# When a two-layer kernel caches its prepared weights, and which PSUM banks its matmuls use

**Trace summary.** The page is one execution under the profiler, slowest core; times in us unless marked ns, Lnnn a source line. Parts: engine busy times, 40 slices in busy tenths (PEclk is TensorE's granted clock), DMA queues, the critical chain, the costliest instruction groups (busy, mean ns, idle before and its releaser), DMA issues.

```text
span 3792.7 us, 25453 instructions; the slowest of 8 cores (3681.2 to 3792.7 us)
## 1 busy us (share of the span) xinstructions
PE 2151.2 (57%) x9091; PEld 964.1 (25%) x9272; DVE 1210.2 (32%) x1620; ACT 714.2 (19%) x520; POOL 378.5 (10%) x336
## 2 busy tenths in 40 slices
PE   1044454515767224665565765765497555994992
PEld 0021121212223112222322332322243232432441
DVE  0145545420111335454311124444411134113114
ACT  0110000063444110000533440000402330005000
POOL 4516654000000000000000000000000000000000
PEclk9996777857888567787787877887688777886896
DMA  3567776427665554665277653677336754332332
GB/s 119 193 193 249 230 219 227 137 92 237 183 183 167 179 179 146 222 184 175 78 221 244 189 176 157 211 249 236 131 123 215 238 190 181 136 137 87 130 139 111
DMA packets 121580, 672.47 MB, mean 177 GB/s; under 512 B 14288, under 2 KB 15968, under 8 KB 96624
## 3 DMA queue, kind: packets, MB, share of 16 engines
q1 hardware_dynamic: 100080, 442.15, 36.7%
q0 software_dynamic: 19072, 195.13, 15.0%
q10 hardware_dynamic: 2304, 33.56, 2.1%
HBM read 569.03 MB, written 101.74 MB: 177 GB/s over the span
## 4 chain that ended last, share of the span: by engine, by line
DMA 44%; PE 21%; DVE 15%; ACT 11%; issue 5%; POOL 4%; DVEq 0%; SPq 0%; ACTq 0%; POOLq 0%
PE pmm L485 19%; DMA WST<-w2s 18%; DMA WST<-w1s 18%; DVE WSL L402 5%; ACT WSL L417 4%; POOL MHI L254 3%; DMA XS<-x 2%; DMA out<-OS 2%; DVE OS L765 2%; ACT HS L716 2%; ACT HS L685 2%; DMA OS<-mask 1%; ACT HT L218 1%; DVE BNST L515 1%; DVE BNST L571 1%
## 5 line engine op out<-in xcount | busy, mean ns | idle before, releaser
L485 PE MATMUL pmm<-WSL,HT 128*128 128x512 bf16 x8011 | 2021.6, 416 | 933.5 <-DVE ARAW L506 375.0
L485 PEld LDWEIGHTS pmm<-WSL,HT 128*128 128x128 bf16 x8192 | 855.9, 105 | 2089.4 <-issue 1398.2
L402 DVE TENSOR_TENSOR WSL<-WST,BTE 128x1024 bf16<-128x1024 f32 x336 | 475.0, 1422 | 610.8 <-DMA WST<-w1s 573.3
L508 DVE TENSOR_TENSOR ARAW<-pmm,BIASF 128x512 bf16<-128x512 f32 x128 | 88.3, 692 | 1102.9 <-PE pmm L485 1102.8
L417 ACT ACTIVATE WSL<-WST 128x1024 bf16<-128x1024 f32 x288 | 303.9, 1057 | 485.7 <-DMA WST<-w2s 485.2
L208 PE MATMUL ptA<-IDN,HS 128*128 128x128 bf16 x576 | 64.9, 302 | 404.2 <-ACT HS L716 231.8
L685 ACT ACT_TABLE_LOAD x16 | 20.5, 1283 | 1258.7 <-DVE XP L678 1258.5
L208 PEld LDWEIGHTS ptA<-IDN,HS 128*128 128x128 bf16 x576 | 56.8, 140 | 417.9 <-issue 417.5
L254 POOL TENSOR_TENSOR MHI<-MHI 128x1024 int32<-128x1024 int32 (+3 forms) x128 | 159.2, 1244 | 18.4
L506 DVE CAST ARAW<-pmm 128x512 bf16<-128x512 f32 x128 | 82.5, 685 | 246.0 <-PE pmm L485 245.5
L515 DVE BATCH_NORM_STATS2 BNST<-ARAW 128x6 f32<-128x512 bf16 x256 | 158.3, 681 | 6.6
(11 more groups left out here) (57 smaller groups left out, 745.2 us busy)
## 6 DMA issues: line engine op xcount, KB each, us to landing
WST<-w1s SPq DMA_DIRECT2D x336, 512.0 KB, 4.3
WST<-w2s SPq DMA_DIRECT2D x288, 512.0 KB, 4.4
XS<-x POOLq DMA_DIRECT2D x56, 1024.0 KB, 6.2
WSL<-c2m SPq DMA_DIRECT2D x28, 2048.0 KB, 7.8
WSL<-c1m SPq DMA_DIRECT2D x22, 2048.0 KB, 8.1
OS<-mask POOLq DMA_DIRECT2D x16, 2048.0 KB, 10.3
XP<-mask POOLq DMA_DIRECT2D x16, 2048.0 KB, 12.9
c2m<-WSL POOLq DMA_DIRECT2D x16, 2048.0 KB, 11.3
```

The source lines that it names most:

```text
L402: ins = v.tensor_tensor(dst, src, mk, op=OP.mult)
L485: ins = t.matmul(acc_bank(use8, nsl, tt), st_ap, mv_ap, start=(kh == 0 and j == 0), stop=(kh == 1 and j == KTS - 1))
L508: ins = v.tensor_tensor(dst, acc_bank(use8, nsl, tt), BIASF[:, nsl * 512:(nsl + 1) * 512], op=OP.add)
```

**Timings so far.**

| what | value |
|---|---|
| time, median of 2 | 3764.05 us (3759.23 to 3768.88) |
| the profiled execution's own time | 3794.24 us |
| its span, slowest core (core 6) | 3792.7 us; the eight cores 3681.2 to 3792.7 |
| PE busy | 2151.2 us (57%) |
| DVE, ACT, POOL busy | 1210.2, 714.2, 378.5 us |
| HBM read, written | 569.03 MB, 101.74 MB |
| chain that ended last, by engine | DMA 44%, PE 21%, DVE 15%, ACT 11%, issue 5%, POOL 4% |
| its two largest DMA entries | WST<-w2s 18%, WST<-w1s 18% |
| store of a slab, c2m<-WSL, issue to landing | 11.3 us (2 MB) |

**Task.**

```python
block_mask = mask.reshape(nb, 32, kb, 32).sum(axis=(1, 3)) > 0
w_masked   = weight0 * repeat32x32(block_mask)
x = x + layernorm(einsum('bsk,nk->bsn', layernorm(x), w_masked))         # layer 0
x = x + layernorm(einsum('bsi,oi->bso', layernorm(x), sign(weight1)) + bias)  # layer 1
```

**Patch.** Every slab is converted and stored in chunk 0, and read back in chunks 1 to 3 (32 conversions and 96 reads). The saved mask expansion (btea) goes, and so do the early preparations of the first four slabs of a chunk. From layer 1 of chunk 0 on, odd output groups accumulate in ptA and ptB, which otherwise hold the transposes; the transposes of the next layer then wait for the last eviction from there.

```diff
-            if layer == 1:
-                wr = 0 if sl < 3 else (1 if sl < 9 else 2)
-            else:
-                wr = 1 if sl < 6 else 2
-
-            if c <= wr:
+            if c == 0:
...
-                if c == wr:
-                    @blk.gpsimd
-                    def _(g):
-                        wt(g, ready)
...
+                @blk.gpsimd
+                def _(g):
+                    wt(g, ready)
+                    sn = "sC%d" % (su % 2)
+                    g.dma_start(cm_d[layer][sl, :, :], buf[:, :]
+                                ).then_inc(sem[sn], 16)
...
-        def acc_bank(use8, nsl, tt):
+        def acc_bank(split, nsl, tt):
+            if split and nsl % 2 == 1:
+                return (ptA if tt < 2 else ptB)[:, (tt % 2) * 512:
+                                                (tt % 2 + 1) * 512]
             return pmm[:, tt * 512:(tt + 1) * 512]
...
+            split = not (c == 0 and layer == 0)
...
+                        if split and nsl % 2 == 1 and tt == 0:
+                            wt(t, ht_mark(NT - 1))
-                        prev_use = nsl - 1
+                        prev_use = nsl - (2 if split else 1)
...
-                pre_w.append(emit_w_load_prep(c, 0, 0))
-                pre_w.append(emit_w_load_prep(c, 0, 1))
                 emit_p0_part1(c, [1, 2, 3])
-                for sl2 in (2, 3):
-                    pre_w.append(emit_w_load_prep(c, 0, sl2,
-                                                  slab_free=fwd_done(sl2 - 2)))
...
+                    if tt == 0 and prev_ev[0] is not None:
+                        pt_m = prev_ev[0].get("pt")
+                        if pt_m is not None:
+                            extra.append(pt_m)
```

More of the change, by code:

```diff
@@ L32 @@
 SEMS = ["sW0", "sW1", "sWs0", "sWs1", "sX0", "sX1", "sY0", "sY1", "sM", "sM1", "sC0", "sC1",
-        "sB", "sO", "sA", "sE0", "sE1", "sBw",
+        "sB", "sO", "sA",
         "vW", "vW2", "vMM", "vEv", "vSd", "vTr", "vTe", "vNm", "vSt", "vAs",
@@ L52, in build @@
     btd_d = nc.dram_tensor("btd", [128, 16], BF16, kind="Internal")
-    btea_d = nc.dram_tensor("btea", [8, 128, 512], BF16, kind="Internal")
     es = contextlib.ExitStack()
@@ L112, in build @@
         bte_freed = {}
-        bte_freed_p = {}
         bte_ready = {}
-        btea_w = {}
-        wst_sched = []
         def vds_edge(v, ins):
@@ L306, in _ @@
                 if nsl >= 2:
-                    wt(g, bte_freed[(0, nsl - 2)])
-                    wt(g, btea_w[nsl - 2])
+                    wt(g, bte_freed[nsl - 2])
                 bteb = BTE[nsl % 2]
@@ L321, in _, with emit_w_load_prep @@
                 res["m"] = ("sB", cnt["sB"])
[L322 to L330, removed]
+            bte_ready[nsl] = res["m"]
+        def emit_w_load_prep(c, layer, sl):
             su = state["slab_uses"]
@@ L336, in emit_w_load_prep @@
             if su >= 2:
-                free_marks.append(slab_free or slab_done.get(su - 2))
+                free_marks.append(slab_done.get(su - 2))
                 free_marks.append(cachew_use.get(su - 2))
-            if layer == 1:
-                wr = 0 if sl < 3 else (1 if sl < 9 else 2)
-            else:
-                wr = 1 if sl < 6 else 2
-            if c <= wr:
-                q_load = {}
[L347 to L361, removed]
+            if c == 0:
+                q_load = {}
+                L1B = NSL * NQ
                 @blk.sync
@@ L369, in _ @@
                         if prior >= 0:
-                            ps, pv = wst_sched[prior]
-                            s.wait_ge(sem[ps], pv)
+                            if prior >= L1B:
+                                s.wait_ge(sem["vW2"], prior - L1B + 1)
+                            else:
+                                s.wait_ge(sem["vW"], prior + 1)
                         sn = "sW%d" % (u % 2)
@@ L387, in _ @@
                             if q == 0:
-                                wt(v, bte_ready[(c, nsl)])
+                                wt(v, bte_ready[nsl])
                                 for fm in free_marks:
@@ L405, in _ @@
                         if kh == 1:
-                            bte_freed[(c, nsl)] = ("vW", cnt["vW"])
-                            bte_freed_p[nsl % 2] = ("vW", cnt["vW"])
+                            bte_freed[nsl] = ("vW", cnt["vW"])
                 else:
@@ L422, in emit_w_load_prep @@
                 ready = res["m"]
-                if c == wr:
-                    @blk.gpsimd
-                    def _(g):
-                        wt(g, ready)
[L428 to L433, removed]
+                @blk.gpsimd
[4 more added lines that the diff above has]
+                                ).then_inc(sem[sn], 16)
+                    cnt[sn] += 16
+                    cachew_use[su] = (sn, cnt[sn])
+                    cachew_data[(layer, sl)] = (sn, cnt[sn])
             else:
@@ L440, in _ @@
                         wt(s, fm)
-                    if c == wr + 1:
+                    if c == 1:
                         wt(s, cachew_data[(layer, sl)])
@@ L450, in emit_w_load_prep @@
             return ready, su
-        def acc_bank(use8, nsl, tt):
+        def acc_bank(split, nsl, tt):
+            if split and nsl % 2 == 1:
+                return (ptA if tt < 2 else ptB)[:, (tt % 2) * 512:
+                                                (tt % 2 + 1) * 512]
             return pmm[:, tt * 512:(tt + 1) * 512]
         def emit_slab_mm(c, layer, sl, ready, su, ev_at, ht_mark, site,
-                         pre_tt=None, use8=False, tr_base=0, bank_guard=None):
+                         pre_tt=None, tr_base=0, bank_guard=None):
             nsl, kh = sl // 2, sl % 2
             mm_marks = {}
+            split = not (c == 0 and layer == 0)
             interleave = pre_tt is not None and c >= 1
@@ L479, in _ @@
                         elif nsl == 0 and prev_ev[0] is not None:
-                            wt(t, prev_ev[0][tt])
+                            wt(t, prev_ev[0]["pm"][tt])
                     for j in range(KTS):
@@ L484, in _ @@
                         mv_ap = WSL[su % 2][:, j * 512:(j + 1) * 512]
-                        ins = t.matmul(acc_bank(use8, nsl, tt),
+                        ins = t.matmul(acc_bank(split, nsl, tt),
                                        st_ap, mv_ap,
@@ L505, in _ @@
                         if layer == 0:
-                            ins = v.tensor_copy(dst, acc_bank(use8, nsl, tt))
+                            ins = v.tensor_copy(dst, acc_bank(split, nsl, tt))
                         else:
-                            ins = v.tensor_tensor(dst, acc_bank(use8, nsl, tt),
+                            ins = v.tensor_tensor(dst, acc_bank(split, nsl, tt),
                                                   BIASF[:, nsl * 512:(nsl + 1) * 512],
@@ L778, in build @@
             t0 = c * TC
-            pre_w = []
             if c == 0:
@@ L823, in ht_mark @@
                     return ("vTe", _tb + 2 * tt + 2)
[L825 to L830, removed]
+                pend = emit_w_load_prep(c, layer, 0)
                 for sl in range(NSL):
                     if sl + 1 < NSL:
-                        nxt = (stash[sl] if sl < len(stash)
-                               else emit_w_load_prep(c, layer, sl + 1))
+                        nxt = emit_w_load_prep(c, layer, sl + 1)
                     ready, su = pend
@@ L847, in build @@
                         pend = nxt
-                prev_ev[0] = {tt: ev_at[(7, tt)] for tt in range(NT)}
+                if single_pt:
+                    prev_ev[0] = {"pm": {tt: ev_at[(7, tt)] for tt in range(NT)},
+                                  "pt": None}
+                else:
+                    prev_ev[0] = {"pm": {tt: ev_at[(6, tt)] for tt in range(NT)},
+                                  "pt": ev_at[(7, NT - 1)]}
                 if layer == 0:
```

**Effect.** Faster: a run takes 11.3% less time than it did.

The changed kernel takes 3339.7 us (median of 11; 10 runs of the kernel before gave 3764.05 us). The ratio is 0.8869, with a 95% interval from 0.8836 to 0.8902: 11% faster.

What follows compares the result with a forecast made beforehand. Where slabs are converted, transfers and the converting engine were taken to bound the kernel. 3793 - 521 (chunks 1, 2) - 80 (accumulators) + 140 (chunk 0) = 3332 us; median 30 us lower, about 3300 us, between 3180 and 3430 us.

Steps and rivals of the forecast that it cites:

- Main cause: In chunks 1 and 2, transfers and the converting engine bound, not the matmuls; with slabs read back: -521 us.
- Chunks 1 to 3: Chunks 1 and 2 each cost 651 us like chunk 3, -521 us; second banks in three chunks, -80 us.
- the end of chunk 0: Chunk 0 of the kernel before was put at ending at 1250 us, from 2,012 of its 2,048 matmuls.
- Second banks: At the start of chunks 1 to 3, two more slabs run meanwhile: 27 us off each, -80 us together.
- Chunk 0: Storing 32 slabs instead of 3 costs 73 us, and as much again between layer 0's mask chains: +140 us.
- the forecast price: In chunk 0, converting with a store costs 2.5 us more a slab than with few stores.
- The prediction's strongest counter-case: In chunk 0, 61 MB of added stores move at about 125 GB/s, nothing overlapping: +490 us, total 3733 us; within 2%: 0.03.
- From span to median: For the whole kernel, the median lies 30 us below the profiled execution's 3332 us, so about 3300 us.

**Why the prediction was right, and which terms were off.**

The time was forecast at 3300 us and measured at 3339.7 us; the direction and the range held. The sum for the profiled execution, 3332 us, met the measured 3329 us by luck: two errors of some 125 us cancelled.

**Main cause: right.** The prediction said that transfers and conversions bound chunks 1 and 2, and that a chunk that only reads back prepared slabs runs at the matmuls' pace. With the caching alone, and all accumulators in their old banks, the kernel took about 3406 us against 3754 us, 9 of the 11%. With the second banks alone, and the slabs prepared as before, it took 3696 us (ratio 0.985). The kernel is faster because chunks 1 and 2 no longer convert their slabs: a slab in chunk 1 took 24.6 us while it was loaded as 4 MB of float32 and converted, and takes 13.8 us now (465 matmuls in 100 us) with a 2 MB read that lands in 8 us. Of these 10.8 us a slab PE stood idle for 8.4 (busy for 132 of 200 us before, all the time now), and 2.4 are its granted clock, 0.83 before and 1.00 now. Chunks 1 and 2 fell from 1838.6 to 1174.0 us together.

**Chunks 1 to 3: right in kind, too small in size.** The forecast took 651 us, chunk 3 of the kernel before, as what a cached chunk costs. Measured were 610 to 613 us a chunk without the second banks and 587 to 589 us with them. The 651 us were read from one core, core 6, whose matmuls were slow in that stretch. Core 0 of the same execution ended chunks 2 and 3 like this (first and last start at the end of each row; the second begins inside the eviction group):

```profile
L508 DVE TENSOR_TENSOR ARAW<-pmm,BIASF x5: 691/692/692, 3000.9 to 3056.3; 128x512 bf16<-128x512 f32 x5
...
L508 DVE TENSOR_TENSOR ARAW<-pmm,BIASF x4: 692/692/693, 3654.3 to 3664.7; 128x512 bf16<-128x512 f32 x4
```

That is 3664.7 - 3056.3 = 608 us, near what the caching alone measured. By the same rows cores 0 to 5 took 608 to 614 us, core 7 took 646 us and core 6 took 651 us. The matmul line of core 6 in chunk 3 of before, and of the changed kernel's core 3, in 20 us each (PE and its weight loads, PEld, with their counts; granted clock third from the end):

```profile
3240.00:3260.00 20.00, 19.86 (x81) 8.57 (x82) 0.87 0.37 142
```

```profile
2800.00:2820.00 20.00, 20.00 (x95) 9.00 (x94) 1.00 0.39 143
```

PE is busy without a break in both, and 81 against 95 matmuls (82 against 94 weight loads) go through at a granted clock of 0.87 and 1.00. In the kernel before, cores 0 to 5 had 1.00 in such stretches of chunk 3. The term failed because one core's stretch was taken for the kernel's cost, without a look at its clock and the other cores. Chunks 1 to 3 together gave 727 us; the forecast, with the banks, had 601 us. Of the 126 us between them some 120 are three chunks put at 651 us in place of about 611 us. Another 15 us are the end of chunk 0, put at 1250 us by the count of matmuls where the last eviction began at 1234.8 us; the trace has only 8,011 of the 8,192 matmuls, so the count ran late. The banks gave 9 us less than was forecast.

**Second banks: right.** Forecast were 27 us in each of three chunks, because two more slabs can run while the first eviction stands behind the previous chunk's final sum. Measured were 24 us a chunk, 71 us in all, as the difference between the caching with and without the banks; the wait is 32 to 38 us without and 10 to 12 us with them.

**Chunk 0: the term that failed.** Forecast were +140 us for 29 more stores; measured were +263 us (1234.8 to 1498.2 us). Layer 0 gave 205 of them (its end moved from 743.6 to 948.5 us), and not by slower loads: VectorE's wait for weight loads there was 189 us where it had been 232 us. The main cause is an order of work. The stores were put into GpSimd's in-order program between the mask reductions. A store waits for a conversion (GpSimd stood 335 us for these), so the next mask chain can't start before that; and VectorE's program has the mask's step ahead of the next conversions. Two engines that had run side by side took turns, in rounds of 105 us, and VectorE's wait for the mask went from 7 to 329 us. With the same bytes and only the mask chain ahead of the stores, the kernel took 3219.1 us where the changed kernel took 3334.9 us, and layer 0 ended 115 us earlier. The other 90 us of the 205 stayed with that order too; there conversions stood 104 us for stores that were issued late, and what of the 90 us is this and what is traffic stays open. The prediction saw the stores between the mask chains and priced this at some 70 us; it looked at GpSimd's order alone and not at VectorE's.

The Trainium skill's page "PSUM — Partial Sum Buffer", section "Engine vs sequencer instructions", says that the queues of VectorE and GpSimd are strictly first in, first out. The trace agrees: GpSimd stood 26.2 us for the conversion that a store at 456.1 us needed, and only at 456.6 us issued the next load of the mask, which needed nothing from the store.

**Layer 1 of chunk 0: longer waits for loads, at more than the forecast price.** In this layer ScalarE converts. Its waits for weight loads were, in the changed kernel from 1040 to 1500 us and then in the kernel before from 830 to 1235 us:

```profile
ACT WSL L389 <- DMA WST<-w2s: 258.0, 110, 10.4
```

```profile
ACT WSL L417 <- DMA WST<-w2s: 201.1, 111, 8.4
```

57 us more, with 13 more stores, and chunk 0 after the end of layer 0 became 58 us longer (491.2 to 549.7 us). That is some 4.4 us a store, where the forecast had 2.5 us for traffic. No run took these stores away alone, so that their traffic is the cause is argued from this wait. The prediction's strongest counter-case, added stores at 125 GB/s with nothing beside them, would have made chunk 0 490 us longer; it became 263 us longer.

**From span to median: off by 40 us.** The forecast took off 30 us because the profiled execution of before lay that far above its median. That excess belonged to that execution: its slowest core, core 6, took 60 us longer than core 0, and 43 of these lie in chunk 3, at the lower clock. The changed kernel's profiled execution (3330.3 us) is no slower than its others.

**What to carry to other kernels.**

When work is prepared once and used several times, prepare and store it at the first use, unless the store itself is the bottleneck; price the later uses from a stretch that already runs without the preparation, on several cores and with its clock. Before a store is put into an engine's program, list what that store waits for and what stands behind it, and then what the engines waiting for that wait hold up in turn: here an order of 105 us a round against 86 to 91 us cost 116 us with the same bytes. A wait charged to an eviction is worth little to a second buffer if the evicting engine is late because of the same work that the next matmul needs.

**What was not expected of the hardware.**

Cores of one execution that do the same work had different granted clocks in the same part of the program. In chunk 3 of the kernel before, core 6 ran at 0.85 to 0.92 over most of its stretches while PE was busy throughout, and core 7 at 0.85 to 0.92 in the stretches read; they took 651 and 646 us. Cores 0 to 5 had 1.00 in such stretches and took 608 to 614 us. Cores 4 to 7 share a die, so this is not a whole die at a lower clock. In the changed kernel all eight cores had 1.00 from 2800 to 2900 us with PE busy throughout. The runs don't show why.
